# A causal attention kernel whose row-maximum pass is moved into the two row halves of the TensorE array

### What is the reference?

```python
q = jnp.einsum('bsd,dhk->bshk', resid, W_Q)
k = jnp.einsum('bsd,dhk->bshk', resid, W_K)
v = jnp.einsum('bsd,dhk->bshk', resid, W_V)
scores = jnp.einsum('bqhc,bshc->bhqs', q, k)
scores = scores / jnp.sqrt(jnp.asarray(d_head, dtype=scores.dtype))
scores = jnp.where(causal_mask, MASK_FILL, scores)
probs = jax.nn.softmax(scores, axis=-1)
z = jnp.einsum('bhqs,bshc->bqhc', probs, v)
```

### Which lines change?

A chunk is now one step for both heads. Its two matmuls contract over 64 rows each, the high parts of q and k: head 0 in rows 0 to 63 of the array, head 1 in rows 64 to 127, into two ring banks one after the other. So the maximum is that of the scores of the high parts. Where the two banks are neighbours and nothing is masked, VectorE takes both maxima with one instruction over 2 x 512 elements; else with one each. The chunk waits for the high parts alone, and the scores wait for the DMA copies. The list of chunks is by query block (40 steps a unit instead of 80), and PATTERN, the chunks run ahead and the first order are new.

```diff
-def chunks_of(n):
-    q = block_of(n)[1]
-    return [("chunk", n, t, c) for c in range(q + 1) for t in range(TPB)]
-
-
-def chunk_width(n, t, c):
-    return QB if c < block_of(n)[1] else P * (t + 1)
+def chunks_of(q):
+    return [("chunk", q, t, c) for c in range(q + 1) for t in range(TPB)]
+
+
+def chunk_width(q, t, c):
+    return QB if c < q else P * (t + 1)
...
-AHEAD_SLOTS, AHEAD_GROUPS, AHEAD_CHUNKS, AHEAD_TURNS = 2, 6, 12, 2
+AHEAD_SLOTS, AHEAD_GROUPS, AHEAD_CHUNKS, AHEAD_TURNS = 2, 6, 6, 2
 
 PATTERN = """
-cccscspcsptcs
-cpposscscccs
-ppcpcsccspogstgppcs
-pspcscsccpcps
-pcszspoccsvs
-pptvccsscppcscs
-sccspppcpscoccs
-ccsppppsszptccps
-sccsscpcps
-cpcsccscppcscs
-poccgsppstspccpps
-sccpsscpcs
-pspsvcpsps
-pocssccppccscs
-pccpscsgppss
-pztgpppsppsppss
-ppogssvspps
-pccccscpcscspcs
-cpscpscpcgttss
-pgpppspspppss
-oz
+cscpscspcppsccotcscs
+scpscppsptocsggpppsc
+psspcscscpspcspzssoc
+cpspvpptvstcspsppcss
+psoccspspcsppccpsssc
+pscsspcspczspcpppsso
+ccspppccsgppsstsgpss
+pppsspspptosvspsspsp
+vspsspgpsssppspppssp
+sppppogspspcsspccsps
+csppsccppsstgsstgpps
+ssppppppszoz
...
-ALL_CHUNKS = [x for n in range(NBLK) for x in chunks_of(n)]
+PAIRED = True
+ALL_CHUNKS = [x for q in range(NQ) for x in chunks_of(q)]
...
-    order += groups[0:4] + chunks[0:4] + [values[0]] + chunks[4:6] + [("turn", 0, 0)] + chunks[6:8] + [groups[4], ("turn", 0, 1)]
-    order += scores[0:2] + [groups[5]] + scores[2:4] + [values[1]] + chunks[8:10] + [values[2]] + chunks[10:12] + [values[3], ("w", 0, 1)]
+    order += groups[0:4] + chunks[0:3] + [values[0]] + chunks[3:4] + [groups[4], ("turn", 0, 0), ("turn", 0, 1)]
+    order += scores[0:2] + [groups[5]] + scores[2:4] + [values[1]] + chunks[4:5] + [values[2]] + chunks[5:6] + [values[3], ("w", 0, 1)]
...
-RING_AT = places(("chunk", "turn", "values", "group", "peaks", "scales"))
+def ring_places():
+
+    at, r = {}, 0
+    for x in ORDER:
+        if x[0] in ("chunk", "turn", "values", "group", "peaks", "scales"):
+            at[x] = r
+            r += 2 if x[0] == "chunk" else 1
+    return at, r
+
+
+RING_AT, RING_USES = ring_places()
...
-            def chunk(r, m, n, t, c):
-
-                w = chunk_width(n, t, c)
-                bank, most = bank_of(r)[:, 0:w], row_max[:, n % MAXES, t, c:c + 1]
-                if c == block_of(n)[1]:
-                    nc.vector.tensor_tensor_reduce(out=bank, in0=bank, in1=mask_q[:, QB - w:QB], scale=1.0, scalar=NEG,
-                                                   op0=ALU.add, op1=ALU.max, accum_out=most).then_inc(ring_read, 1)
+            def chunk(r, m, q, t, c):
+
+                w = chunk_width(q, t, c)
+                if c < q and r % RINGS < RINGS - 1:
+                    dve.wait_ge(ring_ready, r + 2)
+                    first = RING + r % RINGS
+                    at = 2 * q % MAXES
+                    nc.vector.tensor_reduce(row_max[:, at:at + 2, t, c], psum[:, first:first + 2, :], axis=AX.X,
+                                            op=ALU.max).then_inc(ring_read, 2)
                 else:
-                    nc.vector.reduce_max(most, bank, AX.X).then_inc(ring_read, 1)
-                if ("chunk", n, t, c) == chunks_of(n)[-1]:
-
-                    dve.wait_ge(ring_read, r + 1)
-                    nc.vector.tensor_reduce(neg_max[:, n % 2, :], row_max[:, n % MAXES, :, 0:block_of(n)[1] + 1],
-                                            axis=AX.X, op=ALU.max, negate=True).then_inc(neg_ready, 1)
+                    for h in range(2):
+                        dve.wait_ge(ring_ready, r + h + 1)
+                        bank, most = bank_of(r + h)[:, 0:w], row_max[:, (2 * q + h) % MAXES, t, c:c + 1]
+                        if c == q:
+                            nc.vector.tensor_tensor_reduce(out=bank, in0=bank, in1=mask_q[:, QB - w:QB], scale=1.0, scalar=NEG,
+                                                           op0=ALU.add, op1=ALU.max, accum_out=most).then_inc(ring_read, 1)
+                        else:
+                            nc.vector.reduce_max(most, bank, AX.X).then_inc(ring_read, 1)
+                if ("chunk", q, t, c) == chunks_of(q)[-1]:
+
+                    dve.wait_ge(ring_read, r + 2)
+                    for h in range(2):
+                        nc.vector.tensor_reduce(neg_max[:, h, :], row_max[:, (2 * q + h) % MAXES, :, 0:q + 1],
+                                                axis=AX.X, op=ALU.max, negate=True).then_inc(neg_ready, 1)
...
-                    dve.wait_ge(ring_ready, r + 1)
+                    if what != "chunk":
+                        dve.wait_ge(ring_ready, r + 1)
...
-                h, q = block_of(n)
-                w = chunk_width(n, t, c)
+            def chunk(r, m, q, t, c):
+
+                w = chunk_width(q, t, c)
                 tile = TPB * q + t
-                if t == 0 and h == 0:
+                if t == 0:
 
                     g = max(groups_of(m).index(("q", q)), groups_of(m).index(("k", c)))
-                    pe.wait_ge(ring_read, RING_AT[("group", m, g)] + 1)
-                    for at in (m * GROUPS + g - 1, m * GROUPS + g):
-                        pe.wait_ge(copied[at % 2], 32 * (at // 2 + 1))
-                bank = ring_bank(r)
-                last = nc.tensor.matmul(bank[:, 0:w], qa[:, h, P * tile:P * tile + P], ka[:, h, QB * c:QB * c + w],
-                                        start=True, stop=True)
-                last.then_inc(ring_ready, 1)
+                    pe.wait_ge(hi_ready, (m * GROUPS + g) * 2 + 2)
+                for h in range(2):
+                    rows = slice(C * h, C * h + C)
+                    nc.tensor.matmul(ring_bank(r + h)[:, 0:w], qa[rows, h, P * tile:P * tile + P], ka[rows, h, QB * c:QB * c + w],
+                                     start=True, stop=True).then_inc(ring_ready, 1)
...
+                if h == 0 and u == 0:
+
+                    g = max(groups_of(m).index(("q", q)), groups_of(m).index(("k", k // TPB)))
+                    for at in (m * GROUPS + g - 1, m * GROUPS + g):
+                        pe.wait_ge(copied[at % 2], 32 * (at // 2 + 1))
```

More of the change, by code:

```diff
@@ L1192, in feed_forward_tensor @@
             out_projection(0)
-            pe.wait_ge(ring_read, len(RING_AT))
+            pe.wait_ge(ring_read, RING_USES)
             pe.wait_ge(z_done, UNITS * NBLK)
```

### What did one profiled run look like?

How to read it: one execution, slowest core, us unless ns; L and a number is a source line. 1 busy time by engine, 2 the same in 40 slices (tenths; PEclk the granted TensorE clock), 3 DMA queues, 4 the chain that set the end, 5 groups by cost and what they waited for, 6 DMA issues and landing times.

```text
span 1757.1 us, 54055 instructions
## 1 busy us (share of the span) xinstructions
PE 1684.1 (96%) x21839; PEld 1153.6 (66%) x21839; DVE 1433.2 (82%) x3368; ACT 1496.4 (85%) x3169; POOL 1356.1 (77%) x833
## 2 busy tenths in 40 slices
PE   4799999999999999999999999999999998899997
PEld 2466666666666666666666666666666666677765
DVE  7978888878888887878798989898878773888885
ACT  4599999999999999999998999999999995355355
POOL 3498989898989898989897989898989896233233
PEclk9999999999999999999999999999999999999999
DMA  4004020202020212132212020202111242032220
GB/s 138 13 14 110 14 62 14 61 16 56 20 56 17 58 17 59 17 107 89 59 17 58 17 59 18 59 17 56 20 52 24 56 143 82 23 138 73 85 73 25
DMA packets 113209, 91.83 MB, mean 52 GB/s; under 512 B 73152, under 2 KB 100032, under 8 KB 111808
## 3 DMA queue, kind: packets, MB, share of 16 engines
q1 hardware_dynamic: 112960, 88.38, 18.7%
HBM read 33.82 MB, written 20.97 MB: 31 GB/s over the span
## 4 chain that ended last, share of the span: by engine, by line
PE 73%; ACT 14%; issue 4%; DVE 4%; POOL 3%; DMA 1%; SPq 1%; DVEq 0%; ACTq 0%
PE psum L1130 12%; PE psum L1013 10%; PE psum L983 10%; PE psum L1017 10%; PE psum L954 7%; PE psum L1041 6%; PE psum L1039 6%; PE psum L1043 5%; ACT p_parts L685 5%; ACT p_full L686 5%; PE psum L968 4%; POOL p_parts L581 2%; PE psum L1019 1%; ACT qa L671 1%; DMA ka<-ka 1%
## 5 line engine op out<-in xcount | busy, mean ns | idle before, releaser
L581 POOL TENSOR_TENSOR p_parts<-p_full,p_parts 128x1024 f16<-128x1024 f32 (+1 forms) x640 | 1162.0, 1844 | 196.1 <-ACT p_full L686 194.1
L685 ACT ACTIVATE p_parts<-psum 128x512 f16<-128x512 f32 (+3 forms) x1280 | 724.9, 566 | 62.4 <-PE psum L1017 35.5
L686 ACT ACTIVATE p_full<-psum 128x512 f32<-128x512 f32 (+3 forms) x1280 | 731.9, 574 | 0.0
L752 DVE TENSOR_REDUCE row_max<-psum 128x1 f32<-128x512 f32 x768 | 484.6, 682 | 15.9 <-PE psum L983 12.6
L1039 PE MATMUL psum<-v,p_parts 128*128 128x65 f16 x4352 | 487.1, 193 | 7.3 <-POOL p_parts L581 4.5
L1041 PE MATMUL psum<-v,p_parts 128*128 128x64 f16 x4352 | 488.5, 194 | 0.0
L1043 PE MATMUL psum<-v,p_parts 128*128 128x65 f16 x4352 | 486.1, 192 | 0.0
L1039 PEld LDWEIGHTS psum<-v,p_parts 128*128 128x128 f16 x4352 | 406.5, 97 | 82.8 <-POOL p_parts L581 11.2
L1041 PEld LDWEIGHTS psum<-v,p_parts 128*128 128x128 f16 x4352 | 402.6, 97 | 70.0
L1013 PE MATMUL psum<-qa,ka 128*128 128x512 f16 (+3 forms) x1280 | 443.6, 347 | 3.8 <-ACT p_full L686 3.4
L1017 PE MATMUL psum<-qb,kb 128*128 128x512 f16 (+3 forms) x1280 | 443.4, 347 | 2.8 <-DVE qb L765 2.7
(11 more groups left out here) (147 smaller groups left out, 2538.1 us busy)
## 6 DMA issues: line engine op xcount, KB each, us to landing
zT_dram<-z_T SPq DMA_DIRECT2D x16, 1024.0 KB, 4.6
qb<-qa SPq DMA_DIRECT2D x128, 64.0 KB, 1.9
ka<-ka SPq DMA_DIRECT2D x128, 64.0 KB, 1.9
shared_z<-zT_dram SPq DMA_DIRECT2D x4, 2048.0 KB, 8.5
x_hi<-zT_dram SPq DMA_DIRECT2D x4, 2048.0 KB, 9.5
shared_z<-xT_dram SPq DMA_DIRECT2D x8, 512.0 KB, 7.4
x_lo<-x_dram SPq DMA_DIRECT2D x8, 512.0 KB, 10.0
out_dram<-qa SPq DMA_DIRECT2D x8, 512.0 KB, 3.3
```

Source lines behind the costliest of these rows:

```text
L581: nc.gpsimd.tensor_tensor(p_lo[:, at % NP, cols], p_full[:, at % NP, cols], p_hi[:, at % NP, cols], ALU.subtract).then_inc(probs_split, 1)
L685: nc.scalar.activation(p_hi[:, at % NP, to], lane_bank(a)[:, P * f:QB], ACT.Exp, scale=1.0 / SCORE)
L686: nc.scalar.activation(p_full[:, at % NP, to], lane_bank(a)[:, P * f:QB], ACT.Exp, scale=1.0 / SCORE).then_inc(lane_read, 1)
L752: nc.vector.reduce_max(most, bank, AX.X).then_inc(ring_read, 1)
```

### How long did it take before?

| what | before |
| --- | --- |
| median of 3 runs | 1759.3 us (1758.61 to 1762.43) |
| span of the profiled execution | 1757.1 us |
| TensorE busy | 1684.1 us, 96% |
| ScalarE busy | 1496.4 us, 85% |
| VectorE busy | 1433.2 us, 82% |
| GpSimd busy | 1356.1 us, 77% |
| share of the chain of waits on TensorE | 73% |

### What happened to the run time?

Run time went up by 6.1%.

The changed kernel takes 1867.2 us (median of 4 runs, 1864.9 to 1868.8) against 1759.0 us for the kernel before (4 runs on the same chip). The ratio is 1.061, with a 95% interval from 1.059 to 1.062. It is slower by 108 us.

The account below looks back on a forecast made before the run. TensorE was taken to bound the attention. Side-by-side halves save 115 us; changes give back 56 and waits 20, so 1759 - 39 = 1720 us, range 1670 to 1815.

Parts of the forecast that it names:

- TensorE sets the pace: In the attention stretch TensorE is busy 396.53 of 400 us, so time spared or charged there reaches the end.
- The two halves of the array stream side by side: Paired chunk matmuls in two row halves overlap, so half of their 229 us of stream goes: 115 us saved.
- 1024 changes between halves and full array: On TensorE, 16 x 32 x 2 changes around runs of chunks, at an estimated 0.055 us each, give back 56 us.
- waits of a pair for ring banks and for GpSimd: 20 us taken off the saving because a pair needs two of four ring banks and GpSimd is nearly as full.
- The way to a slower kernel: Each change empties the array fully, 1024 x 0.17 = 174 us, plus 20 of waits against 115 saved: 1838 us; slower 0.38.
- VectorE is not the bound: VectorE merges 1024 elements into one reduction instead of two of 682 ns, and does not limit the kernel.

### Why was the prediction wrong?

The forecast was 1720 us with a range of 1670 to 1815, and faster at 0.55. The kernel takes 1867.2 us, against 1759.0 before.

- TensorE sets the pace, so whatever it is spared or charged reaches the end. This held for what it is charged: contracting over half the rows alone, in the otherwise unchanged kernel, put 11.0 us of gaps into each of 16 units, 176 us, and the kernel became 159 us slower (one run). For what it is spared no run shows it by itself.
- The two halves of the array stream side by side and save 115 us. This held. The chunk stream went from 14.51 to 7.57 us a unit, 111 us in all.
- 32 runs of chunks a unit make 1024 changes between halves and full array, at an estimated 0.055 us each 56 us. The count held; the size was off. From the full array into a half it is 98 ns, back 105 ns (median gaps). In the changed kernel this is 6.15 us a unit, 98 us. So the packing of the array was worth 111 - 98 = 13 us, not 59. The way to a slower kernel that the prediction named, 0.17 us for each change, was too dear, and its 1838 us would have come for a wrong reason.
- Another 20 us for waits of a pair for ring banks and for GpSimd. This is the step that failed. I priced the new order in a round number and did not read it. The waits, the small gaps and the half clock came to 7.6 us a unit, 122 us, and the largest was a kind that the sum did not have: a turn that waits for VectorE's maxima.
- The clock was not in the sum at all. At its lower level the stream took 1.80 us a unit more, 29 us of the 122.
- VectorE is not the bound. As an average this held: it is busy 298 us of 400, and with the two maxima of a pair taken one by one the kernel takes 1863.8 us. But the average hid the one place in each unit where TensorE stands until VectorE has worked through its queue.

The forecast missed by 147 us. By the sum, about 102 of them are these waits and the clock, 42 the changes of the array and 4 the stream.

The main cause of the measured outcome is that the new steps and their order make TensorE wait and lower its clock, 122 us in all, and that the packing does not pay for this: its changes of the array cost 98 of the 111 us that it saves. The largest wait is at one turn in each unit (the step in which TensorE turns row maxima into rows of qb). It stands right behind the last two pairs whose maxima it needs; TensorE waits 2.45 us for VectorE, and around it the granted clock falls from 1.00 to 0.50 for a stretch, 1.80 us a unit more. Three numbers show it. With the full rows put back but pairs and order kept, the kernel takes 1905.2 us, so the loss does not sit in the row halves; up to 42 us of this kernel's time are new waits before chunks, most of them for the copies that full rows need, but the other 104 us above the kernel before are there without any half-height matmul, with a stall of 2.1 us at the turn in every unit and a fall of the clock near it in eight of twelve. With two pairs more run ahead, so that this turn has more distance, the changed kernel takes 1836.8 us, 30 us less, and the time at the lower clock is 56 us instead of 107. And in the kernel before, turns do not wait for their maxima in the stretch from 240 to 1400 us.

A second group of waits was left as it was: score matmuls stand for ScalarE to free a lane bank, 14.8 us in that stretch against 2.0 before, about 1.6 us a unit. They are the same 14.8 us in the kernel with the turn eased, and 10.5 us with full rows, so they belong mostly to the new order or its pairs; no run tried to remove them.

What stays open: how much of the 78 us that are left with that turn eased is the particular table and how much is the grain of the pair, which takes two of four ring banks and hands both heads' maxima to VectorE at once. Two more orders removed what they aimed at (the wait at the turn; nine runs of chunks a unit) and lost more elsewhere: 1852.4 us, with products waiting for GpSimd, and 1907.4 us, with pairs waiting for ring banks. That points to the grain, but no order free of stalls was found, and it is not shown that there is none. By the sum, an estimate, such an order would end near the time before: 111 us of stream saved against 98 us for the changes of the array.

### What carries over to other kernels?

Before row halves are packed, count the runs of half-height matmuls between full-height ones: here a run cost 0.20 us, and a pair of 512-column matmuls saved 0.21, so a lone pair of full width about breaks even and a narrower one loses. Where TensorE is at 99% with every queue tuned around it, a new order is a cost of its own: look in it for each step that stands right behind the work it needs from a slower engine, and price what that engine has still to do. A stall of TensorE is dearer than its length if the granted clock falls with it: here 2.52 us of waiting a unit brought 1.80 us of slower stream.

### What did the runs show of the hardware?

- Two 64-row matmuls in the two row halves start 3 or 4 ns apart and cover 0.39 us together, as one does alone; two in the same half cover 0.60 us.
- Going from full-height to half-height matmuls costs 98 ns, going back 105 ns (medians over 651 each). The way in is the same whether one chunk or more follow; the way back is 106 ns behind a single chunk and 95 behind two or more. Inside a run of the same half the gap is about 13 ns.
- In the place shown the clock fell from 1.00 to 0.50 behind a stretch in which TensorE was busy 1.54 us of 4, when it was already working again; in six of twelve units it fell while TensorE still stood. Falls near stalls came with half-height (1.80 us a unit lost) and with full-height chunks (1.65 us). With stalls of 1.0 us at that turn in place of 2.45 there were three falls from 240 to 1400 us in place of twelve. With half-height chunks in the old order, without that stall, the mean granted clock in that stretch was 1.00 and only 0.11 us a unit were lost: half-filled matmuls alone did not keep it down.
